# Second attention of a six-block kernel: GpSimd's rests wait for VectorE's rotation sum, and TensorE takes the next scores ahead of the slot weights' turn

## The chip, the cores and the metric

The kernel runs on all eight cores of one Trainium2 chip; each core works on one sequence of 256 tokens. The metric is the device time of the slowest core, in microseconds, as a median of several executions. Engines are called TensorE (PE in the profile, its weight loads PEld), VectorE (DVE), ScalarE (ACT), GpSimd (POOL) and SyncE (SP, which issues the loads).

## The reference, cut to what matters

Six residual blocks follow each other; the one that the change touches is the fourth, a gated slot attention with 16 heads, head width 128 and 64 slots:

```python
def _L1_attn_a_ref(hidden_states, Wq, Wk, Wv, Wg, Wo, Ws1, Ws2, bs2, g_norm_weight):
    q = (hs @ Wq.T).reshape(B, T, H, DK); k = (hs @ Wk.T).reshape(B, T, H, DK)
    q = _rope(q, cos, sin).transpose(0, 2, 1, 3); k = _rope(k, cos, sin).transpose(0, 2, 1, 3)
    v = (hs @ Wv.T).reshape(B, T, H, DV).transpose(0, 2, 1, 3)
    s = hs @ Ws1.T @ Ws2.T + bs2
    s = jnp.clip(s, -CLAMP, CLAMP).reshape(B, T, H, M).transpose(0, 2, 1, 3)
    z = jax.lax.cumlogsumexp(s, axis=2)
    es = jnp.exp(s); enz = jnp.exp(-z)
    A = jnp.where(mask, jnp.einsum('bhtd,bhjd->bhtj', q, k) * scale, 0.0)
    ok = enz * jnp.einsum('bhtj,bhjm->bhtm', A, es)
    qv = jax.nn.softmax(ok, axis=-1)
    W2 = jnp.where(mask, jnp.einsum('bhtm,bhjm->bhtj', qv * enz, es), 0.0)
    o = jnp.einsum('bhtj,bhjd->bhtd', W2, v)
    o_n = o * jax.lax.rsqrt(jnp.mean(o * o, axis=-1, keepdims=True) + EPS) * g_norm_weight
    o_g = o_n * (g * jax.nn.sigmoid(g))          # g = hs @ Wg.T
    return o_g.reshape(B, T, H * DV) @ Wo.T
```

_rope turns each half of the head width against the other: x1 cos - x2 sin and x2 cos + x1 sin.

## The kernel before, in words

The four engines each run a loop over heads, written out by hand, and meet only at semaphores. Step t of each loop holds parts of several heads, in a pipeline: while head t's slot scores are made, head t+2 is projected, head t+1 gets its values and gate, head t-1 its output products and head t-2 its output projection. There are 16 heads; t runs from 0 to 17.

**Precision.** A float32 product of a weight and an activation is made of three products in the engine's faster rounded format: high x high, high x low and low x high (`pe_three`, lines 208 to 210 of the profile). The high part of a weight is a copy by ScalarE (`high`, L1606), the low part ("the rest") is value minus high part, by GpSimd (`low_w`, which calls `pool_low`, L215): two rests of 128x512 per head, part 0 for query and key, part 1 for value and gate, and one of 128x256 for the output weights (`low_wo`). The rests of head t+3 are made in step t.

**TensorE's order in step t before the change.** Scores of t (L1453, out of `qk`, into a_bank), turn of the gated output of t-2 (L1505), w products of t-1 (L1453, out of wT and esT), the projection of query and key of t+2 (12 products, `project_qk`), slot scores of t (`ok_products`, L1473), output products of t-1 (L1496), values and gate of t+1 (12 products; in steps 2, 6 and 10 the slots of the next four heads stand between its halves, L1430), output projection of t-2 (6 products), sums and turned exponentials of t+1 (L1442, L1443, L1448), turn of the slot weights of t (`turn_w`, L1482).

**The rotation of head h.** VectorE multiplies the projected pair by the cosines (`cos_qk`, L1742), ScalarE then copies the halves crosswise (`swap_qk`, L1579 and L1580), GpSimd multiplies by the sines (`rotate`, L1693), and one step later VectorE adds the two (`sum_qk`, L1749), which raises `qk_ready`. Both inputs and the output of the sum and of `rotate` are in SBUF.

**VectorE's order in step t.** Reciprocal of the sums of t (L1768), masked scores of t (L1772, a_a), masked w of t-1 (L1772, a_w), rotation sum of t+1 (L1749), cosine product of t+2 (L1742), low half of the turned output of t-2 (L1815), shift of the slot scores of t: product, maximum, subtraction (L1777, L1779, L1780), in steps 2, 6 and 10 the clipped slots (L1763), mean square of t-1 (L1791), slot weights of t: total, inverse, product, slot weight (L1784 to L1787), gated output of t-1 (L1798), gate of t+1 (L1756).

**GpSimd's order in step t.** The two rests of head t+3, the power of the mean square of t-1 (L1699), `rotate` of t+2, the rest of the output weights of t-1. **ScalarE's order in step t.** Turned slot weights of t-1 (L1614), turned output of t-2 (L1629), high parts of t+3, `swap_qk` of t+2, squares of the output of t-1 (L1621), exponentials of the slot scores of t (L1610), values and tanh of t+1, high part of the output weights, turned exponentials.

SyncE loads the weights of head h into a ring of six, when the output weights' rest of head h-6 is made.

Of the kernel before, what the change touches and what calls it, by code (L numbers as in the profile page):

```python
# [22 lines left out]
P = 128  # L23
CORES = 8
S, D = 256, 256
KC = D // P
# [179 lines left out]
def pe_three(nc, bank, highs, lows, start, stop, **kw):  # L206

    nc.tensor.matmul(bank, highs[0], highs[1], start=start, stop=False, **kw)  # L208
    nc.tensor.matmul(bank, highs[0], lows[1], start=False, stop=False, **kw)  # L209
    return nc.tensor.matmul(bank, lows[0], highs[1], start=False, stop=stop, **kw)  # L210


def pool_low(nc, value, high, low):

    return nc.gpsimd.tensor_tensor(low, value, high.bitcast(F32), ALU.subtract)  # L215
# [1100 lines left out]
def l1_attention_block(nc, sh, loads, following):  # L1316
# [8 lines left out]
    H, DH, M, R = A1_HEADS, 128, A1_SLOTS, A1_LOW  # L1325
# [3 lines left out]
    SPLIT = 3  # L1329
# [6 lines left out]
    w_high, w_low = s("w_high"), s("w_low")  # L1336
    low_done, low_ready, init = s("low_done"), s("low_ready"), s("init")
    qk_done, vg_done = s("qk_done"), s("vg_done")
    qk_cosed, qk_swapped, qk_sined, qk_ready = s("qk_cosed"), s("qk_swapped"), s("qk_sined"), s("qk_ready")
# [12 lines left out]
    with ExitStack() as ctx:  # L1352
# [3 lines left out]
        w_h, w_l = (sb(f"w_{n}", [P, SPLIT, WO], F32R) for n in "hl")  # L1356
        wo_h, wo_l = (sb(f"wo_{n}", [P, SPLIT, D], F32R) for n in "hl")
        x_h, x_l = sb("x_h", [P, KC, S], F32R), sb("x_l", [P, KC, S], F32R)
# [24 lines left out]
        pair = qk_bank[:, :].rearrange("p (a t) -> p a t", a=2)  # L1383
# [7 lines left out]
        @block.sync  # L1391
        def _(sp):
            sh.wait_normed(sp)
            sh.clear_old(sp)
            for h in range(RING, H):
                sp.wait_ge(wo_low, h - RING + 1)
                sp.dma_start(w[:, h % RING, :], d["a1_w"][h]).then_inc(w_in[h][0], 16)
            following.start(sp)

        @block.tensor  # L1400
        def _(pe):
            def project_qk(h):
                pe.wait_ge(w_low, 2 * h + 1)
                if h:
                    pe.wait_ge(qk_swapped, h)
                for a_ in range(2):
                    for kc in range(KC):
                        cols = slice(a_ * D + kc * P, a_ * D + (kc + 1) * P)
                        last = pe_three(nc, pair[:, a_, :], (w_h[:, h % SPLIT, cols], x_h[:, kc, :]),
                                        (w_l[:, h % SPLIT, cols], x_l[:, kc, :]), kc == 0, kc == KC - 1)  # L1410
                last.then_inc(qk_done, 1)

            def project_vg(h, j):
                pe.wait_ge(w_low, 2 * h + 2)
                if h:
                    pe.wait_ge(g_ready, h)
                both = lambda w_, kc: w_[:, h % SPLIT, WV:WO].rearrange("p (a k m) -> p a k m", a=2, k=KC)[:, :, kc, :]
                tokens = slice(j * P, (j + 1) * P)
                for kc in range(KC):
                    last = pe_three(nc, vg[:, j, :, :], (x_h[:, kc, tokens], both(w_h, kc)),  # L1420
                                    (x_l[:, kc, tokens], both(w_l, kc)), kc == 0, kc == KC - 1,
                                    skip_group_check=True)
                if j == CT - 1:
                    last.then_inc(vg_done, 1)
# [21 lines left out]
            def turn_es(h):  # L1446
                for j in range(CT):
                    last = nc.tensor.transpose(esTb[:, j * P:(j + 1) * P], es(h)[:, j, :], sh.ident[:, :])  # L1448
                last.then_inc(esT_done, 1)

            def causal_products(bank, keys, queries):
                for kb in range(CT):
                    last = nc.tensor.matmul(bank[:, kb * S:kb * S + S - kb * P], keys[:, kb * P:(kb + 1) * P],  # L1453
                                            queries[:, kb * P:S], start=True, stop=True, skip_group_check=True)
                return last

            def scores(h):
                pe.wait_ge(qk_ready, h + 1)
                if h:
                    pe.wait_ge(a_ready, h)  # L1460
                causal_products(a_bank, qk[:, h % 2, 1, :], qk[:, h % 2, 0, :]).then_inc(a_done, 1)
# [38 lines left out]
            def turn_o(h):  # L1500
                pe.wait_ge(og_ready, h + 1)
                if h:
                    pe.wait_ge(oT_ready, h)
                for j in range(CT):
                    last = nc.tensor.transpose(oTb[:, j * P:(j + 1) * P], og[:, j, :], sh.ident[:, :])  # L1505
                last.then_inc(oT_done, 1)
# [12 lines left out]
            pe_residual(nc, sh, out)  # L1519
            pe.wait_ge(x_low, KC)  # L1520
            pe.wait_ge(xT_ready, KC)
            project_qk(0)
            pe.wait_ge(*loads.ws1_in)
            for kc in range(KC):
                last = nc.tensor.matmul(o_bank[0:R, 0:S], ws1[:, kc, :], sh.xT[:, kc, :], start=kc == 0, stop=kc == KC - 1)
# [5 lines left out]
            pe.wait_ge(*loads.ws2_in)  # L1531
            slots(0, None)
            project_vg(0, 1)
            project_qk(1)
            slot_sums(0)
            turn_es(0)
            for t in range(H + 2):
                if t < H:
                    scores(t)
                if t >= 2:  # L1540
                    turn_o(t - 2)
                if t == H + 1:
                    pe_stay_busy(nc, sh, vg_bank[:, :], 1)
                if 1 <= t <= H:
                    w2_products(t - 1)
                if t == H:
                    pe_stay_busy(nc, sh, vg_bank[:, :], 1)
                if t + 2 < H:
                    project_qk(t + 2)
                if t < H:  # L1550
                    ok_products(t)
                if 1 <= t <= H:
                    o_products(t - 1)
                if t + 1 < H:
                    project_vg(t + 1, 0)
                    if (t + 2) % GROUP == 0 and t + 2 < H:
                        slots((t + 2) // GROUP, t)
                    project_vg(t + 1, 1)
                if t >= 2:
                    output(t - 2)  # L1560
                if t in (H - 1, H):
                    pe.wait_ge(g_ready, H)
                    pe_stay_busy(nc, sh, vg_bank[:, :], 1)
                if t + 1 < H:
                    slot_sums(t + 1)
                    turn_es(t + 1)
                if t < H:
                    turn_w(t)
            pe_stay_busy(nc, sh, qk_bank[:, :], 3)
# [114 lines left out]
        @block.gpsimd  # L1684
        def _(pool):
            nc.gpsimd.memset(low[:, :], 1.0).then_inc(init, 1)
            nc.gpsimd.memset(ones[:, :], 1.0).then_inc(init, 1)
            pool.wait_ge(*loads.gn_in)
            nc.gpsimd.tensor_scalar(gn_half[:, :], gn[:, :], 0.5, 1.0, ALU.mult, ALU.mult).then_inc(init, 1)

            def rotate(h):
                pool.wait_ge(qk_swapped, h + 1)
                nc.gpsimd.tensor_tensor(swapped[:, h % 2, :, :], swapped[:, h % 2, :, :],  # L1693
                                        rope[:, 1, :].rearrange("p (a t) -> p a t", a=1).broadcast_to([P, 2, S]),
                                        ALU.mult).then_inc(qk_sined, 1)

            def rms_step(h):
                pool.wait_ge(ms_ready, h + 1)
                nc.gpsimd.tensor_tensor(rms[:, :], ms[:, :], sh.minus_half[:, 0:CT], ALU.pow).then_inc(rms_ready, 1)  # L1699

            def low_w(h, part):
                cols = slice(part * WV, (part + 1) * WV)
                pool.wait_ge(w_high, 2 * h + part + 1)
                pool_low(nc, w[:, h % RING, cols], w_h[:, h % SPLIT, cols], w_l[:, h % SPLIT, cols]).then_inc(w_low, 1)

            def low_wo(h):
                pool.wait_ge(wo_high, h + 1)
                pool_low(nc, w[:, h % RING, WO:W_END], wo_h[:, h % SPLIT, :], wo_l[:, h % SPLIT, :]).then_inc(wo_low, 1)

            low_w(0, 0)  # L1710
            low_w(0, 1)
            low_w(1, 0)
            pool.wait_ge(*loads.rope_in)
            rotate(0)
            low_w(1, 1)
            low_w(2, 0)
            rotate(1)
            low_w(2, 1)
            for t in range(H + 1):
                if t + 3 < H:  # L1720
                    low_w(t + 3, 0)
                    low_w(t + 3, 1)
                if t:
                    rms_step(t - 1)
                if t + 2 < H:
                    rotate(t + 2)
                if t:
                    low_wo(t - 1)
            pool_rstd(nc, sh, pool)
# [736 lines left out]
```

## Time and profile before

| what | value |
|---|---|
| median of 3 executions | 728.19 us (727.99 to 728.58) |
| the profiled execution | 726.51 us; span of its slowest core (core 3) 724.7 us |
| spans, cores 0 to 7 | 719.7, 723.5, 717.4, 724.7, 723.9, 718.3, 724.6, 719.7 us |
| mean granted clock, cores 0 to 7 | 0.990, 0.983, 0.992, 0.984, 0.990, 0.990, 0.983, 0.990 |
| busy over the span of core 3 | TensorE 92%, VectorE 71%, ScalarE 65%, GpSimd 59% |
| the second attention | about 296 to 440 us of core 3's span |
| granted clock of core 3, 320 to 430 us | 1.00 in each 10 us |

The span reaches from a core's first instruction to its last. The profile is of the slowest core if no other is named. Times in a row are microseconds, or ns where said; a row of the timeline has the start from the beginning of the span, the duration, the engine, the line, the operation, the tiles out<-in with partitions x elements, the number of merged instructions, and in brackets the idle time of the engine before it and what ended it. The granted clock is 1.00 at TensorE's upper level, 2.4 GHz, and 0.50 at 1.2 GHz.

### The profile page before, as it was taken

To read this page: it belongs to the slowest core of one execution; us is meant where nothing else is said; L and a number is where in the kernel's file an instruction comes from. 1 tells how busy PE (TensorE), PEld (TensorE's weight loads), DVE (VectorE), ACT (ScalarE), POOL (GpSimd) and SP (SyncE) were. 2 spreads that over 40 slices of the span, in tenths; PEclk is the share of its full clock that TensorE was granted. 3 is DMA by queue.
4 is the path that set the end of the run, shared out by engine and by line. 5 is a ranking of instruction groups with operands and counts; after the bars stand their busy time and mean duration, and the time that the engine had idled before them with its cause. 6 is when DMAs were issued, how large, how long until landed. Compare 5 with 4: busy or idle time off the path is not lost. (4 is left out here: it accounts for less than half of the span.)

```text
span 724.7 us, 13020 instructions; the slowest of 8 cores (717.4 to 724.7 us)
## 1 busy us (share of the span) xinstructions
PE 665.0 (92%) x4448; PEld 576.9 (80%) x4448; DVE 513.4 (71%) x1029; ACT 470.4 (65%) x1150; POOL 428.9 (59%) x324
## 2 busy tenths in 40 slices
PE   5899999998899999889999998996799999999898
PEld 4788869996568998589888976964688788788687
DVE  3787755555725555578888874457899999999544
ACT  3655456663227665546666546649999999999263
POOL 3444246754217663656676536810799899899483
PEclk9999999999999999989999999998799999999999
DMA  8334016681305567012222502804423333322050
GB/s 244 133 118 168 2 47 194 196 259 40 134 1 153 172 163 252 2 34 77 73 74 75 187 2 76 232 12 174 140 92 105 105 94 105 105 96 72 12 164 16
DMA packets 30868, 79.72 MB, mean 110 GB/s; under 512 B 4449, under 2 KB 5729, under 8 KB 30450
## 3 DMA queue, kind: packets, MB, share of 16 engines
q1 hardware_dynamic: 30802, 78.88, 34.9%
q8 instruction: 36, 0.59, 0.3%
q14 instruction: 30, 0.25, 0.1%
HBM read 78.47 MB, written 0.39 MB: 109 GB/s over the span
## 5 line engine op out<-in xcount | busy, mean ns | idle before, releaser
L2170 POOL TENSOR_TENSOR ss_hc<-ss_state,ss_crow 128x1024 f32<-128x1024 f32 x63 | 147.3, 2367 | 44.7 <-DMA ss_crow<-ss_c_rows 25.7
L215 POOL TENSOR_TENSOR f_w_l<-ffn_inputs,f_w_h 128x768 fp32r<-128x768 f32 x84 | 137.2, 1650 | 42.3 <-ACT f_w_h L755 42.3
L2255 DVE TENSOR_TENSOR_SCAN ss_state<-ss_decay,ss_dbu 128x1024 f32<-128x1024 f32 x64 | 141.8, 2268 | 2.0 <-ACT ss_decay L2121 1.9
L2034 PE MATMUL ss_y<-ss_hc,ident 128*128 128x256 f32 x512 | 120.0, 385 | 6.0 <-POOL ss_hc L2170 6.0
L2034 PEld LDWEIGHTS ss_y<-ss_hc,ident 128*128 128x128 f32 x512 | 95.5, 193 | 18.4 <-POOL ss_hc L2170 6.9
L2121 ACT ACTIVATE ss_decay<-ss_dt,ss_a_neg 128x256 f32<-128x256 f32 x256 | 106.3, 492 | 0.3 <-DVE ss_state L2255 0.3
L208 PE MATMUL f_gu<-f_x_h,f_w_h 128*128 128x256 f32 x336 | 97.4, 290 | 3.0 <-POOL f_w_l L215 2.1
L209 PE MATMUL f_gu<-f_x_l,f_w_h 128*128 128x256 f32 x336 | 95.0, 283 | 0.0
L210 PE MATMUL f_gu<-f_x_h,f_w_l 128*128 128x256 f32 x336 | 94.8, 282 | 0.0
L215 POOL TENSOR_TENSOR a_w_l<-attn_inputs,a_w_h 128x512 fp32r<-128x512 f32 x48 | 67.1, 1413 | 21.1 <-ACT a_w_h L1606 14.5
L755 ACT ACTIVATE f_w_h<-ffn_inputs 128x768 fp32r<-128x768 f32 x84 | 70.0, 843 | 1.2
L208 PEld LDWEIGHTS f_gu<-f_x_h,f_w_h 128*128 128x128 f32 x336 | 64.1, 191 | 5.9 <-POOL f_w_l L215 5.8
L2137 ACT ACTIVATE ss_scaled_u<-ss_uT,ss_bT 128x256 f32<-128x256 f32 x160 | 67.6, 492 | 0.0
L209 PEld LDWEIGHTS f_gu<-f_x_l,f_w_h 128*128 128x128 f32 x336 | 64.4, 192 | 0.0
L210 PEld LDWEIGHTS f_gu<-f_x_h,f_w_l 128*128 128x128 f32 x336 | 64.3, 191 | 0.0
L836 DVE TENSOR_TENSOR f_bcast<-f_act_g,f_bcast 128x256 f32<-128x256 f32 x66 | 28.2, 427 | 50.6 <-PE f_bcast L699 50.6
L761 ACT ACTIVATE f_act_g<-f_gu 128x256 f32<-128x256 f32 x84 | 32.3, 385 | 42.4 <-PE f_gu L210 42.3
L208 PE MATMUL f_out<-f_w_h,f_hidden_h 128*128 128x256 f32 x168 | 53.3, 317 | 2.2 <-DVE f_hidden_l L841 1.8
L2009 PE MATMUL ss_dbu<-ident,ss_scaled_u 128*128 128x128 f32 x320 | 42.9, 278 | 9.5 <-DVE ss_state L2255 9.1
L2009 PEld LDWEIGHTS ss_dbu<-ident,ss_scaled_u 128*128 128x128 f32 x320 | 36.2, 143 | 17.2 <-issue 12.6
L210 PE MATMUL f_out<-f_w_h,f_hidden_l 128*128 128x256 f32 x168 | 47.3, 282 | 0.0
L209 PE MATMUL f_out<-f_w_l,f_hidden_h 128*128 128x256 f32 x168 | 47.3, 282 | 0.0
(402 smaller groups left out, 1655.4 us busy)
## 6 DMA issues: line engine op xcount, KB each, us to landing
ffn_inputs<-in_f_w SPq DMA_DIRECT2D x84, 384.0 KB, 4.0
ss_crow<-ss_c_rows SPq DMA_DIRECT2D x64, 256.0 KB, 3.1
attn_inputs<-in_a_w SPq DMA_DIRECT2D x16, 640.0 KB, 4.5
attn_inputs<-in_a_w SPq DMA_DIRECT2D x16, 512.0 KB, 5.4
ffn_inputs<-in_f_hot SPq DMA_DIRECT2D x2, 704.0 KB, 10.6
attn_inputs<-in_rt_wqkvg SPq DMA_DIRECT2D x1, 1024.0 KB
attn_inputs<-in_rt_decay SPq DMA_DIRECT2D x1, 1024.0 KB, 10.8
attn_inputs<-in_rt_w_gate SPq DMA_DIRECT2D x1, 768.0 KB, 11.9
```

The lines of the kernel that those rows point to most:

```text
L208: nc.tensor.matmul(bank, highs[0], highs[1], start=start, stop=False, **kw)
L209: nc.tensor.matmul(bank, highs[0], lows[1], start=False, stop=False, **kw)
L210: return nc.tensor.matmul(bank, lows[0], highs[1], start=False, stop=stop, **kw)
L215: return nc.gpsimd.tensor_tensor(low, value, high.bitcast(F32), ALU.subtract)
L755: nc.scalar.activation(w_h[:, t % SPLITS, :], w[:, t % RING, :], ACT.Copy).then_inc(w_high, 1)
L761: nc.scalar.activation(act_g[:, t % BANKS, :], gu[t % BANKS][:, 0, :], ACT.Silu).then_inc(silu_done, 1)
L2009: last = nc.tensor.transpose(dbu[k % SLOTS][:, i, kc, half * P:(half + 1) * P], scaled_u[:, turns(k) % 2, i, half, kc * P:(kc + 1) * P], s ...
L2034: last = nc.tensor.matmul(y[:, m, :], sh.ident[:, :], hc[:, k % DEEP, i, m, :], start=k == 0 and i == 0 and m == 0, stop=k == PAIRS - 1 an ...
L2121: last = nc.scalar.activation(decay[:, k % DEEP, i, m, :], dt[:, m, :], ACT.Exp, scale=a_neg[:, m, 2 * k + i:2 * k + i + 1])
L2137: last = nc.scalar.activation(scaled_u[:, turns(k) % 2, i, half, :], uT[:, half, :], ACT.Copy, scale=bT[:, half, 2 * k + i:2 * k + i + 1])
L2170: nc.gpsimd.tensor_tensor(hc[:, i, 0:n, :, :], state[:, i, 0:n, :, :], crow[:, k % CROWS, 0:n, :].rearrange("p (i a) t -> p i a t", a=1).b ...
L2255: nc.vector.tensor_tensor_scan(state[:, i, :, :, :].rearrange("p i k t -> p (i k t)"), decay[:, i, :, :, :].rearrange("p i k t -> p (i k t)"),
```

## The change

It does two things, both in the loop over heads of the second attention.

GpSimd waits for `qk_ready` t+2, the end of VectorE's rotation sum of head t+1 in step t, before it makes the two rests of head t+3.

TensorE makes the scores of t+1 at the end of step t, between the turned exponentials and the turn of the slot weights of t, where they used to be the first work of step t+1. And `project_qk` is cut in two halves of six products: the query's half of head t+2 comes ahead of the w products of t-1, the key's half behind them; the semaphore `qk_done` is raised at the end of the second half, as before. The set of instructions is the same.

```diff
-            def project_qk(h):
-                pe.wait_ge(w_low, 2 * h + 1)
-                if h:
-                    pe.wait_ge(qk_swapped, h)
-                for a_ in range(2):
-                    for kc in range(KC):
-                        cols = slice(a_ * D + kc * P, a_ * D + (kc + 1) * P)
-                        last = pe_three(nc, pair[:, a_, :], (w_h[:, h % SPLIT, cols], x_h[:, kc, :]),
-                                        (w_l[:, h % SPLIT, cols], x_l[:, kc, :]), kc == 0, kc == KC - 1)
-                last.then_inc(qk_done, 1)
+            def project_qk(h, a_):
+                if a_ == 0:
+                    pe.wait_ge(w_low, 2 * h + 1)
+                    if h:
+                        pe.wait_ge(qk_swapped, h)
+                for kc in range(KC):
+                    cols = slice(a_ * D + kc * P, a_ * D + (kc + 1) * P)
+                    last = pe_three(nc, pair[:, a_, :], (w_h[:, h % SPLIT, cols], x_h[:, kc, :]),
+                                    (w_l[:, h % SPLIT, cols], x_l[:, kc, :]), kc == 0, kc == KC - 1)
+                if a_ == 1:
+                    last.then_inc(qk_done, 1)
...
-            project_qk(0)
+            project_qk(0, 0)
+            project_qk(0, 1)
...
-            project_qk(1)
+            project_qk(1, 0)
+            project_qk(1, 1)
             slot_sums(0)
             turn_es(0)
+            scores(0)
             for t in range(H + 2):
-                if t < H:
-                    scores(t)
                 if t >= 2:
                     turn_o(t - 2)
+                if t + 2 < H:
+                    project_qk(t + 2, 0)
...
                 if t + 2 < H:
-                    project_qk(t + 2)
+                    project_qk(t + 2, 1)
...
                     turn_es(t + 1)
+                    scores(t + 1)
                 if t < H:
                     turn_w(t)
...
             for t in range(H + 1):
                 if t + 3 < H:
+                    pool.wait_ge(qk_ready, t + 2)
                     low_w(t + 3, 0)
                     low_w(t + 3, 1)
```

## Rows read from the trace of the kernel before

**Rows 1.** Timeline of core 3, an ordinary head on VectorE.

```profile
340.71 1.56 DVE L1749 TENSOR_TENSOR a_qk<-a_cosed,a_swapped 128x512 f32<-128x512 f32 x1
...
343.82 0.29 DVE L1780 TENSOR_TENSOR a_ok<-a_ok,a_top 128x128 f32<-128x128 f32 x1
...
344.80 0.17 DVE L1791 TENSOR_SCALAR a_ms<-a_squares 128x2 f32<-128x2 f32 x1 [0.69 <-ACT a_square L1621]
...
345.00 0.29 DVE L1784 TENSOR_REDUCE a_total<-a_exps 128x2 f32<-128x128 f32 x1
...
345.41 0.27 DVE L1786 TENSOR_TENSOR a_exps<-a_exps,a_enz 128x128 f32<-128x128 f32 x1
...
345.71 0.29 DVE L1787 TENSOR_TENSOR a_slot_w<-a_exps,a_inv 128x128 f32<-128x128 f32 x1
...
345.92 0.60 DVE L1798 SCALAR_TENSOR_TENSOR a_og<-a_o_bank,a_rms,a_gate 128x128 f32<-128x128 f32 x2
...
348.25 0.55 DVE L1772 TENSOR_TENSOR a_w<-a_w_bank,attn_inputs 128x384 f32<-128x384 f32 x1
...
352.82 0.17 DVE L1791 TENSOR_SCALAR a_ms<-a_squares 128x2 f32<-128x2 f32 x1 [0.69 <-ACT a_square L1621]
```

**Rows 2.** Timeline, the same head on GpSimd; last, all rests (ns min/median/max).

```profile
340.45 2.96 POOL L215 TENSOR_TENSOR a_w_l<-attn_inputs,a_w_h 128x512 fp32r<-128x512 f32 x2 [0.82 <-ACT a_w_h L1606]
...
345.71 1.24 POOL L1693 TENSOR_TENSOR a_swapped<-a_swapped,attn_inputs 128x512 f32<-128x512 f32 x1
...
L215 POOL TENSOR_TENSOR a_w_l<-attn_inputs,a_w_h x48: 1248/1287/1757, 9.4 to 407.5; 128x512 fp32r<-128x512 f32 x48
```

**Rows 3.** Timeline, the same head on TensorE (PEld: weight loads).

```profile
346.06 0.14 PEld L1482 LDWEIGHTS a_w_bank<-ident,a_slot_w 128*64 128x64 f32 x2 [0.43 <-DVE a_slot_w L1787]
...
346.85 0.25 PEld L1505 LDWEIGHTS a_oT_bank<-ident,a_og 128*128 128x128 f32 x2
...
347.27 0.92 PE L1453 MATMUL a_w_bank<-a_wT,a_esT 64*128 64x256 f32 x4
...
348.12 0.19 PEld L208 LDWEIGHTS a_qk_bank<-a_x_h,a_w_h 128*128 128x128 f32 x1
...
349.54 0.75 PEld L1473 LDWEIGHTS a_slot_bank<-a_slot_es,a_a 128*128 128x128 f32 x6
```

**Rows 4.** Timeline of core 3, step 0: GpSimd, then VectorE.

```profile
305.41 4.20 POOL L215 TENSOR_TENSOR a_w_l<-attn_inputs,a_w_h 128x512 fp32r<-128x512 f32 x3
...
308.39 1.37 DVE L1780 TENSOR_TENSOR a_ok<-a_ok,a_top 128x128 f32<-128x128 f32 x1
...
310.13 0.29 DVE L1784 TENSOR_REDUCE a_total<-a_exps 128x2 f32<-128x128 f32 x1 [0.38 <-ACT a_exps L1610]
```

**Rows 5.** Timeline of core 3, VectorE in step 13, without rests.

```profile
414.51 0.68 DVE L1749 TENSOR_TENSOR a_qk<-a_cosed,a_swapped 128x512 f32<-128x512 f32 x1
415.70 0.69 DVE L1742 TENSOR_TENSOR a_cosed<-a_qk_bank,attn_inputs 128x512 f32<-128x512 f32 x1 [0.51 <-PE a_qk_bank L210]
```

**Rows 6.** Timeline of core 3, VectorE in step 6, with slots.

```profile
360.97 0.69 DVE L1763 TENSOR_SCALAR a_slot_in<-a_slot_bank 128x512 f32<-128x512 f32 x1 [0.83 <-PE a_slot_bank L1430]
361.58 0.16 DVE L1791 TENSOR_SCALAR a_ms<-a_squares 128x2 f32<-128x2 f32 x1
...
369.72 0.17 DVE L1791 TENSOR_SCALAR a_ms<-a_squares 128x2 f32<-128x2 f32 x1 [0.69 <-ACT a_square L1621]
```

**Rows 7.** First two turns on TensorE: windows (third from last: clock), timelines, cores 3 and 4.

```profile
312.00:314.00 2.00, 2.00 (x7) 1.42 (x5) 0.93 (x2) 1.10 (x3) 1.34 (x2) 0.50 0.00 0
...
311.23 0.41 PE L1482 MATMUL a_w_bank<-ident,a_slot_w 128*64 128x128 f32 x2 [2.06 <-DVE a_slot_w L1787]
...
321.17 0.41 PE L1482 MATMUL a_w_bank<-ident,a_slot_w 128*64 128x128 f32 x2
...
311.51 0.41 PE L1482 MATMUL a_w_bank<-ident,a_slot_w 128*64 128x128 f32 x2 [2.06 <-DVE a_slot_w L1787]
...
319.02 0.41 PE L1482 MATMUL a_w_bank<-ident,a_slot_w 128*64 128x128 f32 x2 [0.59 <-DVE a_slot_w L1787]
```

## The prediction, on record before the change was run

> The stage is the second attention (sixteen heads), some 296 to 440 us of the slowest core's span. A head's work on VectorE: masked scores, masked second weights ("w"), rotation sum, cosine product, low half of the turned output, shift of the slot scores (product, maximum, subtraction), mean square, slot weights (total, inverse, product, slot weight), gated output. I write S for the end of the rotation sum and W for the end of the slot weight.
>
> **What bounds the kernel now.** I read the cores first (the table above: core 3 is slowest with 724.7 us, core 4 has 723.9), then the timeline of one head on each engine, then three odd heads. In the ordinary head of [rows 1] the sum runs 340.71 to 342.27 = S, although it adds no more than the same instruction in [rows 5], which takes 0.68. The subtraction starts at S+1.55, the mean square at S+2.53 after idling 0.69 for ScalarE's squares, the total 0.20 later, and the slot weight ends at 346.00 = W = S+3.73. The gated output ends at W+0.52, masked w starts at W+2.25. Mean square to mean square is 8.02, so the next sum starts at W + (8.02 - 3.73 - 1.56) = W+2.73, 0.48 behind masked w. On this chain VectorE idles only for the squares, and those come late because ScalarE swaps halves only after the cosine product, which follows the sum. TensorE is nearly full: it idles 0.43 before the turn of the slot weights and 0.17 before the w products [rows 3], hence 8.02 - 0.60 = 7.42 of work per head.
>
> [Rows 2] show GpSimd: two rests (w_l) from 340.45 to 343.41, 2.96 for two, where one alone takes 1.25. So the sum and the rests hold each other up: 0.26 after the first rest's start the sum asks, gets through only after it, and the second rest waits in turn.
>
> **The change, part by part.**
>
> *GpSimd's wait.* Each pair of rests starts at S instead of beside the sum. The sum falls from 1.56 to 0.68: -0.88 a head for 13 heads, those that still have rests behind them (t = 0 to 12). Queued behind the waiting rests are the power of the mean square, the rotation product and the output weights' rest; the power is needed only at S+2.6, so the later start alone costs nothing. No DMA issue is passed; the loads wait for the output weights' rest, which moves by under 1.5 us, while the weights that they fetch are first read two heads (16 us) later.
>
> But where do the rests now fall? With the 0.06 that a semaphore takes (346.00 to 346.06 in [rows 1] and [rows 3]) they run S+0.06 to S+1.31 and on to S+2.56. The subtraction, with both inputs in SBUF, asks at S+1.55, in the middle of the second. The first pass of the trace has just this case [rows 4]: three rests run 305.41 to 309.61, the subtraction starts at 308.39 and takes 1.37 instead of 0.29, ending 0.15 behind the last rest; the total starts 0.37 after that. Here: subtraction ends S+2.71, total S+3.08 instead of S+2.73. That gives back 0.35.
>
> The Trainium skill's SBUF — State Buffer (Terms) says that VectorE and GpSimd take the shared port pair as "an exclusive lock" for a whole instruction, not as a split of bandwidth. By it the block is the whole 1.2 us above; by a split, subtraction and rest would each be stretched by about the other's length, some 0.3, and hidden behind the squares. The 1.37 of [rows 4] agrees with the lock.
>
> *The second collision.* The mean square now follows the subtraction directly, at about S+2.65 (squares are ready at S+2.5), while the total waits until S+3.08 for the exponentials. Today the rotation product on GpSimd starts 0.91 after the mean square, at 345.71, in the same 10 ns as the slot weight [rows 1, 2]: VectorE wins, and the product is 1.24 long. After: rotation at S+2.65+0.91 = S+3.56; product of slot weights at S+3.08+0.41 = S+3.49; slot weight would start at S+3.79. The rotation waits out the short product, gets the memory, and the slot weight, 0.23 later, is blocked for all of it. It ends 0.15 behind a rotation of about 1.2: W = S+4.90 instead of S+3.73. For a lead of this size [rows 4] is the precedent: each next rest followed the last with no gap for the subtraction that asked about as it started.
>
> *TensorE's order.* Scores leave the place behind the turn of the slot weights and fill the 0.43 idle before it. The turned output, which they separated from it, now meets its input: gated output ends W+0.52, so it starts at W+0.58, loads 0.25, W+0.83. Then half a projection: twelve products take 348.12 to 349.54 = 1.42 [rows 3], half is 0.71, W+1.54. Then the w products, 0.92 (348.19 - 347.27), done W+2.46, masked w at W+2.52 instead of W+2.25. So this part costs the VectorE chain 0.27 a head and frees TensorE. The sum's end moves to W+2.52+0.48+0.68 = W+3.68. The projection's end (W+2.46+0.71+0.28 = W+3.45 at most) is before the cosine product needs it. Bounds of the move: 0 if the w products start as the transposed weights arrive, 0.4 if every restart of TensorE costs 0.1 more.
>
> *The sum for a head.* 4.90 + 3.68 = 8.58 against 8.02: **+0.56**.
>
> *Heads with slots* (t = 2, 6, 10; [rows 6]). VectorE waits 0.83 for the slots' products behind the subtraction, which hides the block; the mean square is last, so no second collision. Such a head changes by -0.88+0.27 = -0.61; the one behind it by +0.56. Pair (8.76+8.14 = 16.90 today): about -0.05, and as the 0.12 by which the second is long today comes from TensorE running late, which the new order covers in part, -0.1.
>
> *The first and last heads.* t = 0: the rest of head 2 precedes the sum already, nothing moves. t = 1: core 4, whose clock held, took 319.02 - 311.51 = 7.51 [rows 7]; there is no gated output to wait for yet, both collisions come: +0.5 (estimate). t = 13 has no rests: today its cosine product waits 0.51 for TensorE [rows 5] and the head is about 0.3 shorter; the new order ends the projection sooner: -0.3. From t = 14 nothing.
>
> Sum: +0.5 (t = 1), five ordinary heads (4, 5, 8, 9, 12) +2.8, three pairs -0.3, t = 13 -0.3: **+2.7**.
>
> *The clock.* On cores 1, 3 and 6 TensorE idles 2.06 before the first turn, then works at the lower level, 1.2 GHz (granted 0.50 at 312 to 314 in [rows 7]); on core 3 the head takes 321.17 - 311.23 = 9.94, on core 4, behind the same 2.06, 7.51. The first scores now stand in that gap (about 0.7 of it). If that keeps the clock up, core 3 wins up to 2.43 and core 4 (723.9+2.7 = 726.6) is slowest; if not, core 3 has 727.4. I take 727.0, +2.3 on 724.7. The profiled execution took 726.51, 1.8 beyond its span, and lies 0.2% under the median of 728.19; so 728.8 for a profiled run, **730.5** for the median.
>
> **Rivals.**
>
> 1. *Slot weight goes first* (faster). If the rotation loses the race for the slot weight too, or comes after it, the slot weight ends at S+3.79+0.29 = S+4.08, a head is 4.08+3.68 = 7.76, -0.26. Five heads -1.3, pairs 3 x (-0.61-0.26-0.1) = -2.9, t = 1 and 13 -0.6: -4.8, **723.4**. It decides on 0.23 us of lead; for it: today VectorE wins a tie; against: a tie isn't a lead. Chance 0.2.
> 2. *No collision decides* (faster). The subtraction passes between the rests or meets them at little cost: 3.73+3.68 = 7.41, TensorE's 7.42 now the bound: -0.60. Five heads -3.0, pairs about -3.3 (TensorE's work binds there, with the slots some 16.90 - 2 x 8.02 = 0.9 more), ends -0.8: -7.1, **721.1**. Against it: the 1.37. Chance 0.08.
> 3. *The parts cancel.* The subtraction's block alone in some heads, both in others, or the second collision shorter than the whole rotation by half a microsecond: 8.58 becomes 8.0, and the change does nothing that can be told. **727 to 729.5**. Chance 0.12.
> 4. *The clock falls.* TensorE idles 8.58-7.42 = 1.16 a head in two pieces; should that take it to the lower level as the 2.06 did on core 3, every such head costs up to 2.43 more. From the second such head on it is beyond my range: **735 and more**. Against: none of today's 0.43 and 0.17 per head [rows 3] brings a fall (the table above), and each new piece is under the 2.06 behind which core 4 held. Chance 0.04.
>
> My forecast has 0.56. Its own range is 729.0 to 732.5: pairs and t = 1 are each open by 0.5, the w products' lateness by 0.13 to 0.27 a head, the clock by 0.8.
>
> **How the numbers follow.** Range 722.5 to 733.0: it reaches down over rival 1 and leaves out rival 2, 4 and the edges, under 0.2. A difference of 0.2% (1.5 us) is about what a measurement tells from none: faster is under 726.7, slower over 729.6. Faster: rivals 1 and 2, 0.28. Same: rival 3 and the forecast's lower edge, 0.20. Slower: 0.52.
>
> **What would show it.** In the profile after: the sum at 0.68 (right in every branch); the second rest at 1.25; the subtraction at 1.2 to 1.4 in ordinary heads and no longer median 0.29; the slot weight at 1.0 or more and the rotation 1.2 (forecast) or slot weight 0.29 (rival 1); mean square to mean square 8.6 (forecast), 7.8, or 7.4; a wait of masked w for the w products of about 0.27; the turned output waiting 0.4 for the gated output. It is wrong first of all if the slot weight isn't blocked.

## The result, and the profile after

The changed kernel takes 731.34 us as a median of eight executions, the kernel before 728.15 in the same series: ratio 1.0048, 95% interval 1.0035 to 1.0061. It is slower by 0.5%, 3.5 us where 2.3 were forecast. (The comparisons leave out executions in which a die ran at a lowered clock, except for two of experiment 6, one of experiment 8 and one of the kernel before on the chip of both, and heads are read on cores that kept theirs.)

Two cores first, from the view of the cores, and then the page's busy time.

```profile
core 1: 730.3 us, clock 0.986
...
core 3: 725.8 us, clock 0.992
```

```profile
PE 664.3 (91%) x4448; PEld 575.6 (79%) x4448; DVE 519.4 (71%) x1029; ACT 470.7 (64%) x1150; POOL 423.6 (58%) x324
```

VectorE is busy for longer, 519.4 us on core 1 where the page of the kernel before has 513.4 on core 3, although the sum has become 0.9 shorter in eleven steps. Where the time went shows in three of its instructions with two SBUF inputs, from the views of a line of core 1 (ns min/median/max; code lines after the change stand a few further down: sum L1755, subtraction L1786, slot weight L1793).

```profile
L1755 DVE TENSOR_TENSOR a_qk<-a_cosed,a_swapped x16: 679/681/1694, 299.9 to 426.1; 128x512 f32<-128x512 f32 x16
...
L1786 DVE TENSOR_TENSOR a_ok<-a_ok,a_top x16: 291/1193/1205, 307.5 to 433.8; 128x128 f32<-128x128 f32 x16
...
L1793 DVE TENSOR_TENSOR a_slot_w<-a_exps,a_inv x16: 291/1062/1066, 309.3 to 435.4; 128x128 f32<-128x128 f32 x16
```

The medians are where the prediction put them: sum 0.68 instead of 1.56, subtraction 1.19 instead of 0.29, slot weight 1.06 instead of 0.29. An ordinary head follows, from the timeline of core 1; VectorE, then GpSimd, then TensorE. The first row is the sum, which ended at 349.78 = S (start and duration are rounded).

```profile
349.11 0.68 DVE L1755 TENSOR_TENSOR a_qk<-a_cosed,a_swapped 128x512 f32<-128x512 f32 x1
...
351.33 1.20 DVE L1786 TENSOR_TENSOR a_ok<-a_ok,a_top 128x128 f32<-128x128 f32 x1
352.45 0.16 DVE L1797 TENSOR_SCALAR a_ms<-a_squares 128x2 f32<-128x2 f32 x1
352.91 0.28 DVE L1790 TENSOR_REDUCE a_total<-a_exps 128x2 f32<-128x128 f32 x1 [0.30 <-ACT a_exps L1615]
...
353.31 0.27 DVE L1792 TENSOR_TENSOR a_exps<-a_exps,a_enz 128x128 f32<-128x128 f32 x1
353.62 1.07 DVE L1793 TENSOR_TENSOR a_slot_w<-a_exps,a_inv 128x128 f32<-128x128 f32 x1
354.61 0.60 DVE L1804 SCALAR_TENSOR_TENSOR a_og<-a_o_bank,a_rms,a_gate 128x128 f32<-128x128 f32 x2
...
357.30 0.56 DVE L1778 TENSOR_TENSOR a_w<-a_w_bank,attn_inputs 128x384 f32<-128x384 f32 x1 [0.28 <-PE a_w_bank L1454]
357.77 0.68 DVE L1755 TENSOR_TENSOR a_qk<-a_cosed,a_swapped 128x512 f32<-128x512 f32 x1
...
349.87 2.52 POOL L215 TENSOR_TENSOR a_w_l<-attn_inputs,a_w_h 128x512 fp32r<-128x512 f32 x2 [3.27 <-DVE a_qk L1755]
...
353.36 1.18 POOL L1698 TENSOR_TENSOR a_swapped<-a_swapped,attn_inputs 128x512 f32<-128x512 f32 x1
```

```profile
355.26 0.20 PEld L1506 LDWEIGHTS a_oT_bank<-ident,a_og 128*128 128x128 f32 x2 [0.38 <-DVE a_og L1804]
355.43 0.19 PEld L208 LDWEIGHTS a_qk_bank<-a_x_h,a_w_h 128*128 128x128 f32 x1
...
356.34 0.73 PEld L1454 LDWEIGHTS a_w_bank<-a_wT,a_esT 64*128 64x128 f32 x4
357.19 0.19 PEld L208 LDWEIGHTS a_qk_bank<-a_x_h,a_w_h 128*128 128x128 f32 x1
...
357.89 0.75 PEld L1474 LDWEIGHTS a_slot_bank<-a_slot_es,a_a 128*128 128x128 f32 x6
```

Read it against [rows 1 to 3]. The rests run 349.87 to 352.39; the subtraction asks at 351.33 and ends at 352.53, 0.14 behind them. The mean square goes at 352.45, the total only at 352.91, when the exponentials of the late subtraction are there. The rotation starts at 353.36, while the product of the slot weights (353.31) runs; the slot weight asks at 353.62 and ends at 354.69 = W, 0.15 behind the rotation's end at 354.54. Then TensorE waits 0.38 for the gated output, and masked w 0.28 for the w products. Slot weight to slot weight this is 8.66 us, where it was 8.00 on every core.

The heads with slots are next, with the one behind them (core 1, VectorE and then TensorE, beside [rows 6]); the last two rows are those of core 3 before the change.

```profile
361.92 0.16 DVE L1797 TENSOR_SCALAR a_ms<-a_squares 128x2 f32<-128x2 f32 x1
...
362.69 0.29 DVE L1793 TENSOR_TENSOR a_slot_w<-a_exps,a_inv 128x128 f32<-128x128 f32 x1
...
366.18 0.56 DVE L1778 TENSOR_TENSOR a_w<-a_w_bank,attn_inputs 128x384 f32<-128x384 f32 x1 [0.81 <-PE a_w_bank L1454]
...
370.01 0.16 DVE L1797 TENSOR_SCALAR a_ms<-a_squares 128x2 f32<-128x2 f32 x1
...
363.87 0.23 PEld L1483 LDWEIGHTS a_w_bank<-ident,a_slot_w 128*64 128x64 f32 x2
...
362.35 0.29 DVE L1787 TENSOR_TENSOR a_slot_w<-a_exps,a_inv 128x128 f32<-128x128 f32 x1
...
362.88 0.22 PEld L1482 LDWEIGHTS a_w_bank<-ident,a_slot_w 128*64 128x64 f32 x2
```

The slot weight of the head with slots is not held up (0.29) and is ready at 362.98; TensorE loads it only at 363.87, without idle time ahead of it, and masked w of the next head waits 0.81. Before, the load at 362.88 was 0.24 behind the slot weight. Mean square to mean square the two take (361.92 - 352.45) + (370.01 - 361.92) = 17.56, against 16.90 before.

The clock in the second step, beside [rows 7]: TensorE's first two turns on core 3, then windows of core 1 (granted clock third from last).

```profile
310.37 0.41 PE L1483 MATMUL a_w_bank<-ident,a_slot_w 128*64 128x128 f32 x2 [1.44 <-DVE a_slot_w L1793]
...
317.30 0.41 PE L1483 MATMUL a_w_bank<-ident,a_slot_w 128*64 128x128 f32 x2
```

```profile
312.00:316.00 4.00, 4.00 (x20) 3.78 (x19) 2.53 (x6) 1.37 (x3) 2.27 (x2) 0.51 0.00 0
316.00:320.00 4.00, 4.00 (x24) 3.95 (x24) 2.15 (x9) 1.74 (x9) 2.12 (x3) 0.63 0.01 4
```

TensorE's gap ahead of the first turn is 1.44 instead of 2.06, and the second step takes 6.93 on core 3 and six others; core 1 alone falls to the lower level, and it is the slowest core. Before, cores 0, 1, 3, 6 and 7 fell (the prediction names three of them).

The first two steps have rows of their own, from core 3: step 0 (subtraction, slot weight), then step 1 (rests, subtraction, slot weight, rotation). The sum of step 1 ended at 313.53.

```profile
307.50 0.37 DVE L1786 TENSOR_TENSOR a_ok<-a_ok,a_top 128x128 f32<-128x128 f32 x1
...
309.25 1.07 DVE L1793 TENSOR_TENSOR a_slot_w<-a_exps,a_inv 128x128 f32<-128x128 f32 x1
...
313.61 2.56 POOL L215 TENSOR_TENSOR a_w_l<-attn_inputs,a_w_h 128x512 fp32r<-128x512 f32 x2 [3.44 <-DVE a_qk L1755]
...
314.68 0.34 DVE L1786 TENSOR_TENSOR a_ok<-a_ok,a_top 128x128 f32<-128x128 f32 x1
...
316.95 0.29 DVE L1793 TENSOR_TENSOR a_slot_w<-a_exps,a_inv 128x128 f32<-128x128 f32 x1
316.97 1.22 POOL L1698 TENSOR_TENSOR a_swapped<-a_swapped,attn_inputs 128x512 f32<-128x512 f32 x1
```

From the first cosine product to the last low half of a turned output the block takes 144.5 us on the seven cores whose clock held, and took 139.7 on the three that held theirs before; so the work itself grew by 4.8. Over all eight cores of the two traces the mean grew by 3.9, because fewer of them fell.

### The profile page after: what moved, and what is told of

The parts are those of the page before. It is cut to its first block and busy times, and to the rows that moved or that the text cites. A ratio compares the mean times of both kernels' runs of the same rounds, so it can differ in the third digit from the quotient of the medians.

```text
span 730.3 us, 13033 instructions; the slowest of 8 cores (723.1 to 730.3 us)
## 1 busy us (share of the span) xinstructions
PE 664.3 (91%) x4448; PEld 575.6 (79%) x4448; DVE 519.4 (71%) x1029; ACT 470.7 (64%) x1150; POOL 423.6 (58%) x324
## 5 line engine op out<-in xcount | busy, mean ns | idle before, releaser
L215 POOL TENSOR_TENSOR a_w_l<-attn_inputs,a_w_h 128x512 fp32r<-128x512 f32 x48 | 61.7, 1299 | 47.6 <-DVE a_qk L1755 38.2
```

## Experiments

Heads are given as the time from one slot weight's end to the next in ordinary steps, which agreed within 0.03 over the cores and steps, unless said. Ratios are to the kernel before on the same chip, so they can be compared, while medians of different chips (728 to 732 for the kernel before) can't.

**1. The wait alone.**

```diff
                 if t + 3 < H:
+                    pool.wait_ge(qk_ready, t + 2)
                     low_w(t + 3, 0)
```

> GpSimd's wait alone, on TensorE's order of before. Theory (two collisions, brought about by both parts together): the sum falls to 0.68, but with the projection undivided behind the w products the cosine product waits some 0.5 for TensorE, as in step 13 of the kernel before; the squares come that much later, the subtraction's block is hidden behind them, and mean square and total stand 0.2 apart again, so the rotation meets the slot weight in a tie that VectorE wins. Slot weight 0.29, an ordinary head about 7.7 instead of 8.0, the kernel about 725 us. Rival (the wait by itself is the harm): both collisions come, slot weight 1.06, a head about 8.3, the kernel 730 us or more.

Ratio 0.9981 (0.9970 to 0.9992), median 726.71; a head 7.72. Core 2, VectorE and the rotation:

```profile
346.69 0.69 DVE L1743 TENSOR_TENSOR a_cosed<-a_qk_bank,attn_inputs 128x512 f32<-128x512 f32 x1 [0.52 <-PE a_qk_bank L210]
...
348.33 0.59 DVE L1781 TENSOR_TENSOR a_ok<-a_ok,a_top 128x128 f32<-128x128 f32 x1
349.30 0.17 DVE L1792 TENSOR_SCALAR a_ms<-a_squares 128x2 f32<-128x2 f32 x1 [0.39 <-ACT a_square L1621]
...
350.21 0.29 DVE L1788 TENSOR_TENSOR a_slot_w<-a_exps,a_inv 128x128 f32<-128x128 f32 x1
...
350.21 1.24 POOL L1693 TENSOR_TENSOR a_swapped<-a_swapped,attn_inputs 128x512 f32<-128x512 f32 x1
```

The cosine product waits 0.52 for TensorE, so the subtraction asks later and is through before the squares; rotation and slot weight meet at 350.21 and VectorE wins. The wait is no harm by itself. The clock fell on all eight cores in the second step (8.9 to 10.3 us), which may be part of why 0.28 a head gave only 0.2%.

On core 3, in one step, the same tie went the other way, VectorE first and GpSimd 0.01 behind it:

```profile
409.37 1.24 DVE L1788 TENSOR_TENSOR a_slot_w<-a_exps,a_inv 128x128 f32<-128x128 f32 x1
...
409.38 1.09 POOL L1693 TENSOR_TENSOR a_swapped<-a_swapped,attn_inputs 128x512 f32<-128x512 f32 x1
```

That head took 8.67.

**2. TensorE's order alone.** The changed kernel without its one new line for GpSimd.

> TensorE's order alone, GpSimd without its wait. Theory: the rests start beside the sum or a little ahead of it and are through before the subtraction asks; subtraction and slot weight stay 0.29, the sum is about 0.9 to 1.3, masked w waits 0.3 for the w products; an ordinary head about 7.6 to 7.9, the kernel 723 to 726 us. Rival (the order is the harm, by the later w products): a head 8.3, the kernel about 731 us.

Ratio 0.9941 (0.9925 to 0.9956); a head 7.68. The rests now start ahead of the sum (core 0):

```profile
349.74 2.97 POOL L215 TENSOR_TENSOR a_w_l<-attn_inputs,a_w_h 128x512 fp32r<-128x512 f32 x2 [0.48 <-ACT a_w_h L1611]
...
350.70 0.87 DVE L1754 TENSOR_TENSOR a_qk<-a_cosed,a_swapped 128x512 f32<-128x512 f32 x1
...
353.12 0.29 DVE L1785 TENSOR_TENSOR a_ok<-a_ok,a_top 128x128 f32<-128x128 f32 x1
```

The sum waits only 0.2, and the second rest ends at 352.71, before the subtraction asks. Each half of the change makes the kernel faster; only both together make it slower.

**3. The rotation waits for the slot weight**, on top of the changed kernel.

```diff
                 if t + 2 < H:
+                    pool.wait_ge(w_ready, t + 1)
                     rotate(t + 2)
```

> The changed kernel, and GpSimd makes the rotation product of head t+2 only when the slot weight of head t is ready. Theory: the second collision goes, the first stays: slot weight 0.29, subtraction still 1.2, an ordinary head 8.66 - 0.78 = 7.9, the head behind one with slots 0.8 shorter too, eleven such heads: the kernel about 724 us. Rival (the slot weight is long for another reason, and its length costs nothing): 731 us and 8.66 a head.

One execution took 723.50 where the kernel before took 725.78 to 729.08; one is too few to tell, so the kernel ran again.

> The rotation's wait for the slot weight on top of the changed kernel, timed once more. Theory: 7.89 a head again, some 7 us under the changed kernel, 0.5 to 0.8% under the kernel before (ratio 0.992 to 0.995). Rival (the heads' gain is given back outside this block): ratio 0.998 or more.

Ratio 0.9938 (0.9925 to 0.9950); a head 7.89, the head behind the slots 8.49 instead of 9.25; both times the same. Core 0; the last row is TensorE's first turn, ahead of which its gap is now 0.66:

```profile
354.44 1.18 DVE L1787 TENSOR_TENSOR a_ok<-a_ok,a_top 128x128 f32<-128x128 f32 x1
...
357.13 0.29 DVE L1794 TENSOR_TENSOR a_slot_w<-a_exps,a_inv 128x128 f32<-128x128 f32 x1
...
357.50 1.09 POOL L1698 TENSOR_TENSOR a_swapped<-a_swapped,attn_inputs 128x512 f32<-128x512 f32 x1 [0.20 <-DVE a_slot_w L1794]
...
309.68 0.41 PE L1483 MATMUL a_w_bank<-ident,a_slot_w 128*64 128x128 f32 x2 [0.66 <-DVE a_slot_w L1794]
```

One line takes 0.77 off every ordinary head and 1.1% off the kernel (1.0048 to 0.9938). Nine heads had a slot weight of 1.06 (five ordinary ones, three behind slots, and step 0), and the block falls from 144.5 to 137.6, by nine times 0.77; before the change it was 139.7. The second collision is the cause of the loss: with the first left in place the change is a gain.

**4. GpSimd's work between VectorE's two-input instructions.**

```diff
                 if t + 3 < H:
                     pool.wait_ge(qk_ready, t + 2)
                     low_w(t + 3, 0)
-                    low_w(t + 3, 1)
+                if t >= 2:
+                    low_wo(t - 2)
                 if t:
                     rms_step(t - 1)
                 if t + 2 < H:
+                    pool.wait_ge(w_ready, t + 1)
                     rotate(t + 2)
-                if t:
-                    low_wo(t - 1)
+                if t + 3 < H:
+                    low_w(t + 3, 1)
+            low_wo(H - 1)
```

> The changed kernel with GpSimd's work laid into the stretches in which VectorE has no instruction with two SBUF inputs: first rest behind the sum, then the output weights' rest (of one head earlier), the power, and after the slot weight the rotation product and the second rest. Theory: no collision costs anything: sum 0.68, subtraction under 0.8 and hidden behind the squares, slot weight 0.29; an ordinary head 3.73 + 3.76 = 7.5, at TensorE's 7.4; the kernel about 721 us. Rival (TensorE or the later rests bound it): no faster than with the rotation's wait alone, 724 us or more.

Ratio 0.9928 (0.9912 to 0.9944); a head 7.64, 0.14 over the expectation. The subtraction takes 0.65, the slot weight 0.29. Core 3 has the reason: the slot weight is ready, and TensorE, with no idle time ahead of it, isn't.

```profile
346.21 0.29 DVE L1796 TENSOR_TENSOR a_slot_w<-a_exps,a_inv 128x128 f32<-128x128 f32 x1
...
346.96 0.22 PEld L1483 LDWEIGHTS a_w_bank<-ident,a_slot_w 128*64 128x64 f32 x2
```

So 7.64 is TensorE's own pace in the new order. A price came with it: the weights' load, released later, kept ScalarE waiting 2.35 in one head of core 3, and on three cores step 12 took 8.3. Cores 6 and 7 took 7.8 to 8.2 in steps 4 and 5.

**5. The half projection ahead of the turned output**, on the changed kernel.

```diff
-                if t >= 2:
-                    turn_o(t - 2)
                 if t + 2 < H:
                     project_qk(t + 2, 0)
+                if t >= 2:
+                    turn_o(t - 2)
```

> The changed kernel with the half projection ahead of the turned output, so that TensorE no longer waits 0.38 for the gated output before it. Theory: masked w's wait of 0.28 goes, both collisions stay as they are, an ordinary head 8.66 - 0.3 = 8.35, the kernel 3 us under the changed one, about 728. Rival (the earlier w products only meet TensorE's own bound or the same collisions later): 8.66 a head, 731 us.

A head 8.34, masked w no longer waits, slot weight still 1.06; ratio 1.0010 (0.9994 to 1.0026). The wait for the gated output was worth 0.32 a head, and it stands apart from the collisions.

**6. Only the scores moved**, the projection undivided behind the w products, GpSimd's wait kept.

> The changed kernel with the projection undivided behind the w products, so of TensorE's order only the scores are moved. Theory on the collisions: the cosine product waits 0.2 for the projection, squares and mean square come 0.1 to 0.2 later, the rotation starts 0.1 ahead of the slot weight and still wins: slot weight about 1.0, a head about 8.4. Theory on the clock: the scores in the gap of step 0 are what keeps the clock up, so the second step takes 7 to 8 us on nearly all cores, as in the changed kernel. Rivals: the halves make the second collision (slot weight 0.29, a head 7.7); the half projection keeps the clock up (second step 9 to 10 us on most cores).

Ratio 1.0020 (0.9974 to 1.0066), the interval wide by two executions over 737 us. A head took 7.97 on seven cores, and the slot weight 0.29: the expected lead of 0.1 was a tie. On core 1 it flipped in step 7 and stayed lost: slot weights of 1.24 and 1.12, heads of 8.34 to the end. For the clock the run says little: the second and third steps took 15.7 us together on three cores, 17.1 on four, 18.7 on one, so the moved scores alone don't keep it up everywhere.

**7. Only the halves**, the scores back behind the turn of the slot weights.

> The changed kernel with the scores back at the head of the step, behind the turn of the slot weights, and the projection still in halves. Theory on the clock (the scores in the gap of step 0 matter): the gap before the first turn is 2 us or more again and the second step takes 9 to 10 us on most cores. On the heads: w products 0.6 later, both collisions, 9.0 to 9.3 a head, 735 us. Rival (the half projection is what keeps the clock up): second step 7 to 8 us on most cores.

A head 8.99, slot weight 1.06; one execution of 737.65 us beside a median of 731.95 for the kernel before. The heads came as expected. The clock did not: with a gap of 2.08 again the second step took 7.58 on six cores and 9.93 on two. Experiments 6 and 7 also say which part of TensorE's order brings the second collision: with GpSimd's wait, the scores alone leave the slot weight at 0.29, the halves alone make it 1.06.

**8. Subtraction and slot weight with a scalar operand.**

```diff
-                nc.vector.tensor_tensor(ok[:, :, :], ok[:, :, :], wide(top[:, :], M), ALU.subtract).then_inc(shifted, 1)
+                for j in range(CT):
+                    last = nc.vector.tensor_scalar(ok[:, j, :], ok[:, j, :], top[:, j:j + 1], None, ALU.subtract)
+                last.then_inc(shifted, 1)
```

and the same for slot_w with inv.

> The changed kernel, with subtraction and slot weight each written as two instructions of 128x64 with the per-row value as a scalar operand, so with one SBUF tensor input instead of two; nothing is moved and no wait is added. Theory (an instruction is held up by GpSimd only over its second SBUF tensor input): both pass beside rest and rotation at 0.2 each, the collisions are gone, a head about 7.6, at TensorE's own pace, the kernel 721 to 723 us. Rival (any VectorE work from SBUF to SBUF is held up, or GpSimd's are long for another reason): subtraction and slot weight together stay near 1.2 and 1.06, 731 us.

It fell altogether: ratio 1.0241 (1.0213 to 1.0269), a head 9.30. Core 3:

```profile
344.38 1.27 DVE L1787 TENSOR_SCALAR a_ok<-a_ok,a_top 128x64 f32<-128x64 f32 x2
...
346.74 1.64 DVE L1796 TENSOR_SCALAR a_slot_w<-a_exps,a_inv 128x64 f32<-128x64 f32 x2
...
346.47 1.18 POOL L1698 TENSOR_TENSOR a_swapped<-a_swapped,attn_inputs 128x512 f32<-128x512 f32 x1
347.61 0.71 POOL L215 TENSOR_TENSOR a_wo_l<-attn_inputs,a_wo_h 128x256 fp32r<-128x256 f32 x1
```

Instructions with one SBUF tensor input and a per-row scalar are held up too, and two short ones are worse than one: the first half of the slot weight gets through behind the rotation, the second is behind the output weights' rest as well and ends at 348.38, 0.06 after it. The Trainium skill's SBUF — State Buffer (SBUF: two separate sides) counts both kinds: a VectorE instruction with two SBUF inputs, or one in a 2-port performance mode, contends with GpSimd. The held-up one-input instructions agree with it if they ran in such a mode, and which mode they ran in no run here shows.

**9. The two simple cures together**: experiment 3's wait and experiment 5's order.

> The changed kernel with only the rotation's wait and the half projection ahead of the turned output. Theory: the subtraction's block stays and is worth 0.35, 4.08 + 3.4 = 7.5 on VectorE's chain, under TensorE's 7.64: a head takes 7.64, and the kernel is level with the one without any collision, ratio to the kernel before 0.990 to 0.993. Rival (the first collision still counts): 7.8 or more a head, 0.995.

Ratio 0.9915 (0.9902 to 0.9927); a head 7.64, as the kernel without collisions, although the subtraction still takes 1.2: its block of 0.35 is behind TensorE's pace.

**10. The arrangement of experiment 4 with experiment 5's order.**

> The kernel without collisions (GpSimd's work laid between VectorE's instructions of two SBUF inputs), and the half projection ahead of the turned output. Theory (TensorE sets the pace there at 7.64 a head, of which restarts are a part): 7.5 to 7.65 a head, 720 to 722 us, at most 0.1% under the one without this order. Rival (the wait for the gated output still counts): 7.35 a head, 719 us.

Ratio 0.9898 (0.9874 to 0.9922); a head 7.64. It is the lowest ratio of all, 1.0% under the kernel before, but its interval overlaps those of experiment 4 (0.9928) and 9 (0.9915). On two cores step 12 took 8.7 to 8.8.

## Why the prediction was right, and where it was off

**The sum and the two collisions: right, to 0.1 us.** Forecast from S: subtraction ends +2.71, total +3.08, rotation +3.56, slot weight's end +4.90; measured +2.75, +3.13, +3.58, +4.91. Experiment 3 shows that the second one decides, experiment 2 that rests beside the sum avoid both.

**TensorE's order: right in sign, short by 0.08.** W to the next sum's end was put at 3.68 and is 358.45 - 354.69 = 3.76; masked w waits 0.28 as said. The head is 8.66, not 8.58, because the half projection ahead of the w products was put at 0.71 and takes 0.91 (355.43 to 356.34), while the half behind them takes 0.70 (357.19 to 357.89). Most of the difference is a pause of 0.14 (356.20 to 356.34) before the loads of the w products. [Rows 3] have it as 0.17 in the old order, and the prediction subtracted it as idle time to get 7.42 of work per head; but it stays in the new orders (0.17 again in experiments 5 and 9).

**The pairs with slots: wrong in size.** "Pair ... about -0.05, and ... -0.1" was +0.66: the head with slots changed by -0.32 (8.61 to 8.29) where -0.61 was put, the one behind it by +0.98 (8.28 to 9.26) where +0.56 was. The step that failed is that TensorE's lateness would be covered in part by the new order. It grew: the turn's load comes 0.89 behind the slot weight, where it came 0.24 behind, and TensorE now waits 0.38 for the gated output at the start of each such head (the row at 355.26). The lateness costs the next head 9.26 - 8.67 = 0.59. Three pairs are +2.0 instead of -0.3, the largest miss of the sum.

**The second step: wrong in sign.** +0.5 was forecast; on cores whose clock held it went from 7.51 to 6.93. No collision came. In that step there is no turned output yet, so VectorE has no low half to make and the subtraction asks at S+1.15 instead of S+1.55, in the first rest (by half of the row's 2.56 it ends near 314.9), and gets through between the two: 0.34 on core 3, 0.47 at most. The mean square waits 1.02 for the squares, the total follows it directly, and the slot weight starts 0.02 ahead of the rotation. Experiment 2, without GpSimd's wait, has 7.01, so most of this gain is TensorE's order.

**Step 0: right by luck.** "Nothing moves" holds for the sum of it: from the first cosine product to W it is 14.3 before and after. But the subtraction's block of [rows 4] went (1.37 to 0.37), because the rests now wait for the sum, and the slot weight was blocked in its place (0.29 to 1.07).

**Last heads.** Step 13 gave -0.23 of the -0.3; steps 14 and 15, forecast unchanged, took 0.3 more.

**The sum.** -0.6 (second step), five ordinary heads x 0.66 = +3.3, pairs +2.0, last heads +0.1: +4.8, the 144.5 against 139.7, where +2.7 was forecast.

**The clock.** The mean of "stays" and "goes" was taken, which says 0.4 less than the sum. Five cores fell before, one after. On the slowest core nothing was given back in the two traces, as it had fallen both times: its block went from 142.2 to 147.1, its span from 724.7 to 730.3. The median grew by 3.5 only. The mean over cores (3.9 instead of 4.8) makes the clock a likely part of the difference; how much is not shown. That the forecast of 730.5 came within 0.9 of 731.34 is partly luck: the work was underestimated by 2.1.

What decides whether the clock falls stays open, but the traces lean one way. TensorE's idle time ahead of the first turn was 2.04 to 2.10 us in the kernel before and experiments 1 and 7, and 15 of 24 cores fell in the second step. It was 1.39 to 1.44 in the changed kernel and experiments 2, 5 and 6, and 8 of 28 fell (five of them in experiment 6); 1.70 in experiment 8, 1 of 4. It was 0.64 to 0.66 in experiments 3, 4, 9 and 10, where step 0 has no blocked slot weight, and none of 36 fell. Cores with the same gap still differ within one execution, so the gap is not all of it.

**The rivals.** Rival 1 (slot weight first) is what experiments 1 and 3 made happen, at 7.7 and 7.9 a head; in the changed kernel the lead of 0.26 never lost. Rival 2's price was too large: TensorE's pace in the new order is 7.64, not 7.42.

## What to carry to other kernels

Before two engines are made to wait for each other's long instruction, list every instruction of the same kind behind it: an order that ends one collision moves all later ones, and here a 0.29 us instruction blocked by a 1.2 us one gave back 0.77 of the 0.9 that was won, the other block and the later w products the rest and more. When two edits each gain and together lose, look for an instruction whose start they shift by a few tenths. Put the other engine's long work behind a semaphore that marks a stretch free of such instructions, and don't trust a tie.

## What had not been expected of the hardware

Two instructions that start within 0.01 us of each other are served in either order. The slot weight takes 0.29 in most such ties and 1.24 in a few: on core 3 in experiment 1, core 1 in experiments 2 and 6, core 0 in experiment 7. On core 1 of experiment 6 one lost tie led to a rhythm 0.37 a head slower that lasted to the end of the block.

A tensor_scalar from SBUF to SBUF with a per-row scalar is held up by GpSimd like an instruction with two SBUF tensors (1.27 and 1.64 for two). A maximum over the same 128 columns, from SBUF, is not: it takes 0.28 at 351.01 in the changed kernel, in the middle of the rests (349.87 to 352.39). Nor is a total, 0.29 at 310.13 in [rows 4], with a rotation running from 309.56 to 310.70.
